# Deep recommendation tower in one core: tables behind the scratch write, later turns, tiled waits and a new order of the first layer's chunks

## The chip, the cores and the metric

One core of a Trainium2 chip. The metric is the device time of one execution in microseconds, the median of the runs; lower is better.

## The reference

512 samples with 50 categorical fields of 16 numbers each and 16 dense numbers. Each field has its own table (10 of 1,000 rows, 13 of 1,250, the rest of 12,500 or 125,000). The output is

```python
e = stack([tbl_f[ids[:, f]] for f in range(50)], axis=1)   # 512 x 50 x 16
z = all 1225 inner products e[b, i] . e[b, j], i < j
h = relu(concat([z, dense_ctx]) @ W_top1 + b_top1)         # 1241 -> 512
h = relu(h @ W_top2 + b_top2)                              # 512 -> 256
y = h @ W_top3                                             # 256 -> 1
```

## The kernel before, in words

**Rows of the tables.** 24 of the largest fields are gathered: GpSimd issues 96 indirect transfers (L343), six for each of 16 steps of 32 samples, in order, without a wait but for the row numbers. The other 26 fields are picked by matmul against one-hot vectors: 23 small ones (`SMALL`; two matmuls each in `main_part`, L422 and L423, for a high and a low fp32r part of the table) and three mid ones of 12 chunks each (`mid_part`, L450 and L452). Ids are split in a row number and a low part of three bits by VectorE, written to DRAM as bytes (the scratch write, L360) and read back broadcast to all partitions in loads of fields 2 to 5, 6 to 11 and so on (`load_ids`); fields 0 and 1 come by a short cut (`first_ids`, L351), split by VectorE (L819, L820). One-hots are made by VectorE (L852, even fields) and by ScalarE in two passes (L686, L690, odd fields). ScalarE casts each table part to its high half (L659), VectorE subtracts for the low half (L815). VectorE masks what two picks give (L833, `mask`), TensorE adds the masked rows up (`add_up`, L478) and ScalarE copies the sums (`place_sums`).

**Queues.** SP issues nearly all loads in the order of L349 to L406, and waits on the way: for the id split (L358), for the scratch write (L361), for the mid split (`qm_ready`, L378). ScalarE's queue has the first ids (pid), the mid ids, the constants and tables 0 and 1.

**Turns.** `turn_step(k)` (L492) transposes the gathered rows of step k in PSUM tile `tr`; it waits for the gathers of k and for the copy of the step before (`xt_ready`), which ScalarE makes in `place_left` (L697) at a fixed place of its own order.

**Steps.** After the picks, 16 steps: ScalarE (`lay_out`, L750) and VectorE (`spread`, L908) lay a step's rows out block by block, TensorE multiplies them (`multiply`, L592, L597, L603), ScalarE and VectorE take the products (`take`). For steps in `EARLY` the turn and the spread come one step or more ahead; for the others the turn stands right before the product. Each product waits for its own spread and for the takes of two steps before.

**Layers.** The first layer runs over chunks of steps 0-1, 2-3, 4-7, 8-11, 12-13, 14, 15 (`top1(c, start, stop)`, over 13 blocks of the 1,241 inputs; chunks 2 and 3 in three fp32r matmuls a block, L526 to L528, from parts that ScalarE and VectorE split off W1 in `split_w1`; the others in fp32, L519 and L515). ScalarE copies a chunk's sum (`copy_h1`, L758), TensorE transposes it (`turn`, L537), VectorE applies relu (`relu_h1`); the second layer (`top2`, L551), its bias and the last product (`last`) and the turn of the result (`turn_y`, `lay_y`) follow for groups of chunks. Where each piece stands between the steps is written out by hand in the dictionaries `middle` (ahead of the product or the take) and `after` (behind it) of each of the three engines (L630, L776, L973).

Of the kernel before, what the change touches and what calls it, by code (L numbers as in the profile page):

```python
# [33 lines left out]
LOW = 8  # L34
# [40 lines left out]
EARLY = range(1, 8)  # L75
# [94 lines left out]
def build(nc, table, idx, picked_ids, mid_ids, tabs_in, mids_in, const_in, rest_in, w1_in, w2_in, b2_in,  # L170
# [4 lines left out]
    with ExitStack() as ctx:  # L175
# [172 lines left out]
        def _(sp):  # L348
# [7 lines left out]
            load_tabs(2)  # L356
            load_tabs(3)
            sp.wait_ge(qh_ready, 1)  # L358
            small_bytes = scratch[:, 0:SMALL * BATCH]
            sp.dma_start(small_bytes.rearrange("a (p x) -> p a x", p=P), qh8[:, :, :]).then_inc(scratch_ready, 16)  # L360
            sp.wait_ge(scratch_ready, 16)  # L361
# [48 lines left out]
        def _(pe):  # L410
# [44 lines left out]
            def pick_pair(pair):  # L455
# [4 lines left out]
                for g in both:  # L460
                    if g >= SMALL:
                        mid_part(g - SMALL)
                        continue
                    main_part(g)
# [31 lines left out]
            def top1(c, start=0, stop=K1):  # L496
# [4 lines left out]
                if start == 0:  # L501
                    pe.wait_ge(z_a, whole_steps(CHUNKS[c][-1] + 1))
                    pe.wait_ge(z_b, CHUNKS[c][-1] + 1)
                    if 1 < c < len(CHUNKS) - 1:
                        pe.wait_ge(h1_copied, c)
# [3 lines left out]
                for k in range(start, stop):  # L509
# [12 lines left out]
                    for part in PIECES:  # L522
                        if k == part.start and c == SPLIT[0]:
                            pe.wait_ge(w1_lo_ready, part.stop)
# [88 lines left out]
            for pair in range(PICKED // 2 - 1):  # L613
# [3 lines left out]
                if pair in (5, 7, 9):  # L617
                    turn_step((pair - 5) // 2)
# [12 lines left out]
                      6: [(top1, 0, 8)], 8: [(turn, 0), (top1, 1, 8)], 10: [(top2, 0)], 11: [(top1, 2, 9, 12)],  # L631
                      12: [(top1, 3, 3, 6)], 13: [(top1, 3, 8, 11)], 14: [(top1, 4, 4, 8)],
                      15: [(turn, 4), (top1, 5, 0, 8)]}
            after = {0: [(turn_step, 6)], 4: [(turn_step, 7)], 6: [(top1, 1, 0, 4)], 7: [(top1, 1, 4, 8)],
                     8: [(top1, 2, 0, 4), (turn, 1)], 10: [(top1, 2, 4, 9), (turn_y, 0)],
                     11: [(top1, 2, 12), (turn, 2), (top1, 3, 0, 3)], 12: [(top2, 1), (top1, 3, 6, 8)],
                     13: [(top1, 3, 11), (turn_y, 1), (top1, 4, 0, 4), (turn, 3)], 14: [(top1, 4, 8), (top2, 2)],
                     15: [(top1, 5, 8), (turn_y, 2), (top1, 6, 0, 8), (turn, 5), (top1, 6, 8), (top2, 3, 0, 1),
                          (turn, 6), (top2, 3, 1), (top2_last,), (turn_y, 3), (row_of_last,)]}
# [10 lines left out]
        def _(act):  # L650
            act.dma_start(pid[:, :], picked_ids).then_inc(pid_here, 16)
            act.dma_start(mid[:, :], mid_ids).then_inc(mid_here, 16)
            act.dma_start(const[:, :], const_in).then_inc(const_here, 16)
            for i in range(2):
                act.dma_start(tabs[:, TAB_PARTS[i], :], tabs_in[:, TAB_PARTS[i], :]).then_inc(tabs_here[i], 16)

# [65 lines left out]
            for n in range(SMALL):  # L722
                if n == 19:
                    place_left(0)
# [8 lines left out]
            for n in range(SMALL, HOTS):  # L733
                m, c = divmod(n - SMALL, CHUNKS_OF)
                if n in (26, 30, 42, 54):
                    place_left([26, 30, 42, 54].index(n) + 1)
# [34 lines left out]
            def relu_h2t():  # L771
# [4 lines left out]
            after = {1: [(place_left, 6)], 2: [(split_w1, 0)], 3: [(split_w1, 1)], 4: [(split_w1, 2)],  # L776
                     5: [(place_left, 7), (split_w1, 3)], 6: [(copy_h1, 0), (split_w1, 4)], 7: [(split_w1, 5, 6, 7)],
                     8: [(copy_h1, 1), (split_w1, 8, 9, 10)], 9: [(split_w1, 11, 12)], 11: [(copy_h1, 2)], 13: [(copy_h1, 3)],
                     14: [(copy_h1, 4)], 15: [(copy_h1, 5), (copy_h1, 6), (relu_h2t,)]}
# [6 lines left out]
            for k in range(STEPS):  # L786
# [3 lines left out]
                if k + 1 in EARLY:  # L790
                    lay_out(k + 1)
                take(k)
# [4 lines left out]
        def _(dve):  # L797
# [8 lines left out]
            dve.wait_ge(mid_here, 16)  # L806
            nc.vector.tensor_scalar(qm32[:, 0, :], mid[:, :], 3, None, ALU.logical_shift_right).then_inc(mid_split, 1)
# [253 lines left out]
```

## Time and profile before

| | us |
|---|---|
| median of 3 runs | 158.88 |
| lowest, highest run | 157.16, 161.77 |
| the profiled execution's own time | 157.12 |
| its span (first to last instruction) | 155.3 |
| TensorE, VectorE, ScalarE, GpSimd busy | 133.8, 94.4, 78.7, 96.2 |

All times of the rows are counted from the start of the span. The execution's own time is 1.8 us longer than its span. In the page's slices a digit is a tenth of one fortieth of the span (3.9 us); PEclk is the granted TensorE clock in tenths.

### The profile page before, as it was taken

The numbers are of one execution on the slowest core, as the hardware profiler recorded it, in microseconds if no ns is written. First come the engines' busy times: TensorE is split into PE (matmuls) and PEld (weight loads), VectorE is DVE, ScalarE is ACT, GpSimd is POOL, SyncE is SP. The second block draws the span as 40 slices with busy tenths as digits, with TensorE's granted clock in tenths as the row PEclk, the third lists the DMA queues.
The fourth block names the chain that finished last, engine by engine and source line by source line (L and its number), as shares of the span: only waits on it lengthen the run. The fifth ranks groups of instructions, "written<-read, shape, count | busy, mean of one in ns | idle before, by whom it ended". The sixth has DMA issues, their size and how long they took to land.

```text
span 155.3 us, 4867 instructions
## 1 busy us (share of the span) xinstructions
PE 133.8 (86%) x2048; PEld 86.0 (55%) x2048; DVE 94.4 (61%) x229; ACT 78.7 (51%) x175; POOL 96.2 (62%) x100
## 2 busy tenths in 40 slices
PE   0093797969979999798999979599989998999994
PEld 0091444445566756495554537477767774555554
DVE  2366699669999990196998674763343330507152
ACT  2173898399566853196796653651423041324110
POOL 1777777777787877777777777777777770000000
PEclk9999699999999999999999999869999999999999
DMA  4939999699791000000000000000000000000000
GB/s 131 306 85 349 289 389 362 222 336 420 229 319 21 6 6 10 7 11 11 11 11 11 6 11 6 13 9 11 6 11 8 12 11 2 0 4 0 4 0 1
DMA packets 8951, 14.18 MB, mean 91 GB/s; under 512 B 3041, under 2 KB 5857, under 8 KB 8674
## 3 DMA queue, kind: packets, MB, share of 16 engines
q1 hardware_dynamic: 5138, 12.39, 23.0%
q0 software_dynamic: 3072, 0.79, 4.8%
q10 hardware_dynamic: 720, 0.70, 1.3%
q8 instruction: 16, 0.26, 0.7%
q14 instruction: 5, 0.04, 0.1%
HBM read 13.84 MB, written 0.03 MB: 89 GB/s over the span
## 4 chain that ended last, share of the span: by engine, by line
PE 76%; DMA 8%; DVE 8%; issue 4%; ACT 3%; ACTq 0%; DVEq 0%
PE h1p L519 9%; PE gram L592 7%; PE h2p L551 6%; PE gram L450 6%; PE h1p L526 5%; PE gram L452 5%; PE h1p L528 4%; PE h1p L527 4%; DMA scratch<-qh 4%; PE gram L422 4%; PE h2p L519 4%; PE tr L492 3%; DMA z<-scratch 3%; PE gram L597 3%; PE h1tp L537 3%
## 5 line engine op out<-in xcount | busy, mean ns | idle before, releaser
L343 POOL DMA_INDIRECT emb<-in_table,rows x96 | 95.9, 999 | 31.9 <-issue 28.9
L908 DVE TENSOR_SCALAR bd<-xt,const 128x200 f32<-128x200 f32 x80 | 22.2, 344 | 18.4 <-ACT xt L697 17.3
L833 DVE SCALAR_TENSOR_TENSOR masked<-z,const,gram 128x1024 f32<-128x1024 uint8 (+1 forms) x13 | 15.5, 1194 | 10.5 <-PE gram L435 9.3
L750 ACT ACTIVATE bd<-xt,const 128x200 f32<-128x200 f32 x48 | 18.6, 453 | 1.1 <-PE gram L603 0.2
L592 PE MATMUL gram<-bd,xt 128*32 128x80 f32 x512 | 16.4, 237 | 1.8 <-DVE bd L908 1.8
L592 PEld LDWEIGHTS gram<-bd,xt 128*32 128x32 f32 x512 | 12.1, 112 | 10.6 <-DVE bd L908 5.4
L519 PE MATMUL h1p<-w,z 128*64 128x512 f32 (+1 forms) x72 | 15.5, 604 | 1.2 <-ACT z L765 0.8
L690 ACT ACTIVATE onehot<-apart 128x512 fp32r<-128x512 f32 x20 | 12.6, 632 | 6.3 <-PE gram L452 4.9
L422 PE MATMUL gram<-onehot,hi 128*128 128x512 f32 x23 | 11.6, 505 | 4.2 <-DVE onehot L852 2.5
L697 ACT COPY xt<-tr 128x96 f32<-128x96 f32 x16 | 3.9, 242 | 22.4 <-PE tr L492 22.4
L597 PE MATMUL gram<-bd,xt 128*32 128x24 f32 (+1 forms) x512 | 14.6, 187 | 0.0
L597 PEld LDWEIGHTS gram<-bd,xt 128*32 128x32 f32 x512 | 13.9, 109 | 0.1
L610 PE MATMUL h2p<-const 128*128 128x128 f32 x32 | 5.8, 356 | 7.4 <-DMA const<-in_const 7.4
L526 PE MATMUL h1p<-w_hi,z_lo 128*128 128x512 f32 x26 | 11.2, 431 | 1.1 <-ACT h L758 1.1
L852 DVE TENSOR_SCALAR onehot<-qm,const 128x512 fp32r<-128x512 uint16 x27 | 11.3, 477 | 0.0
L450 PE MATMUL gram<-onehot,hi 128*128 128x512 f32 x24 | 10.0, 416 | 0.9 <-DVE onehot L852 0.9
L528 PE MATMUL h1p<-w_hi,z_hi 128*128 128x512 f32 x26 | 10.2, 394 | 0.0
L527 PE MATMUL h1p<-w_lo,z_hi 128*128 128x512 f32 x26 | 10.2, 392 | 0.0
L422 PEld LDWEIGHTS gram<-onehot,hi 128*128 128x128 f32 x23 | 4.9, 211 | 9.4 <-issue 4.1
L423 PE MATMUL gram<-onehot,lo 128*128 128x512 f32 x23 | 9.9, 431 | 0.0
L551 PE MATMUL h2p<-w,h1t 128*128 128x256 f32 (+1 forms) x32 | 9.5, 444 | 0.1
L840 DVE TENSOR_TENSOR w_lo<-w,w_hi 128x512 fp32r<-128x512 f32 x13 | 8.6, 694 | 1.7 <-ACT w_hi L717 1.3
(103 smaller groups left out, 233.8 us busy)
## 6 DMA issues: line engine op xcount, KB each, us to landing
bd<-in_mids SPq DMA_DIRECT2D x3, 768.0 KB, 6.5
emb<-in_table,rows POOLq DMA_INDIRECT x96, 2.4
z<-scratch SPq DMA_DIRECT2D x2, 768.0 KB, 6.3
w<-in_w SPq DMA_DIRECT2D x1, 1536.0 KB, 11.3
w<-in_w SPq DMA_DIRECT2D x1, 1280.0 KB, 8.6
w<-in_tabs SPq DMA_DIRECT2D x4, 256.0 KB, 5.9
w<-in_w SPq DMA_DIRECT2D x2, 512.0 KB, 3.6
z<-scratch SPq DMA_DIRECT2D x1, 640.0 KB, 7.6
```

The lines of the kernel that those rows point to most:

```text
L343: pool.indirect_dma_start(out=emb[:, k, u, h * DIM:(h + 1) * DIM], out_offset=None, in_=table[:, :], in_offset=bass.IndirectOffsetOnAxis(a ...
L422: nc.tensor.matmul(pick[:, g % 4, :], hi[:, g, :], onehot[:, g % NOH, :], start=True, stop=False)
L450: nc.tensor.matmul(pick[:, g % 4, :], mid_hi[m][:, c, :], onehot[:, n % NOH, :], start=c == 0, stop=False)
L519: mm = nc.tensor.matmul(h1_of[c][n * w:n * (w + 1), :], z_of(c)[:, k, :], w1[:, k, :], start=k < ways, stop=k + ways >= K1 - spare)
L526: nc.tensor.matmul(h1p[:, :], of_lo, w1_hi[:, k, :], start=k == 0, stop=False)
L527: nc.tensor.matmul(h1p[:, :], of_hi, w1_lo[:, k, :], start=False, stop=False)
L528: mm = nc.tensor.matmul(h1p[:, :], of_hi, w1_hi[:, k, :], start=False, stop=k == K1 - 1)
L551: mm = nc.tensor.matmul(h2p[0:n, 0:H2], h1t[:, i % 2, m, 0:n], w2[:, m, :], start=m == 0, stop=m == MS - 1)
L592: nc.tensor.matmul(pairs_at(k, b, QUAD * t)[:, :, 0:SET], xt[:, k, b, SET * t:SET * t + QUAD], moving[:, :, SET * t:SET * (t + 1)], start= ...
L597: nc.tensor.matmul(pairs_at(k, b, QUAD * q)[:, :, SET:SET + n], xt[:, k, b, SET * t:SET * t + QUAD], moving[:, :, SET * t + c:SET * t + c ...
L750: cp = nc.scalar.mul(bd[:, k % NBD, o, :, :], xt[:, k, :, 0:FIELDS], const[:, C_MASK + o:C_MASK + o + 1])
L908: cp = nc.vector.tensor_scalar(bd[:, k % NBD, o, :, :], xt[:, k, :, 0:FIELDS], const[:, C_MASK + o:C_MASK + o + 1], None, ALU.mult)
```

## The change

The scratch write is issued by SP ahead of table parts 2 and 3. On ScalarE's queue the mid ids' load moves behind constants and table part 0, and VectorE's split of them into its order at pick 1. In the picks, turns stand after pairs 7 and 9 (steps 0 and 1) and in mid part 0 (step 2) in place of pairs 5, 7 and 9, and ScalarE's copies of them later. Chunk 2 of the first layer waits for each residual tile of W1 by itself, and for the first copy only. Step 8 joins `EARLY`. The orders of all three engines in the steps are rewritten.

```diff
--- before.py
+++ after.py
@@ -72,7 +72,7 @@
 GATHERS = STEPS * PER_STEP_GATHERS
 
 
-EARLY = range(1, 8)
+EARLY = range(1, 9)
 WITH_ACT = 5
 H1, H2 = 512, 256
 MS = H1 // P
@@ -353,11 +353,11 @@
             def load_tabs(i):
                 sp.dma_start(tabs[:, TAB_PARTS[i], :], tabs_in[:, TAB_PARTS[i], :]).then_inc(tabs_here[i], 16)
 
-            load_tabs(2)
-            load_tabs(3)
             sp.wait_ge(qh_ready, 1)
             small_bytes = scratch[:, 0:SMALL * BATCH]
             sp.dma_start(small_bytes.rearrange("a (p x) -> p a x", p=P), qh8[:, :, :]).then_inc(scratch_ready, 16)
+            load_tabs(2)
+            load_tabs(3)
             sp.wait_ge(scratch_ready, 16)
             fields = scratch.rearrange("a (f b) -> a f b", b=BATCH)
             def load_ids(i):
@@ -459,7 +459,7 @@
                     pe.wait_ge(masked_ready, pair - 1)
                 for g in both:
                     if g >= SMALL:
-                        mid_part(g - SMALL)
+                        mid_part(g - SMALL, between={6: [(turn_step, 2)]})
                         continue
                     main_part(g)
                 if both[0] >= SHORTS:
@@ -502,7 +502,7 @@
                     pe.wait_ge(z_a, whole_steps(CHUNKS[c][-1] + 1))
                     pe.wait_ge(z_b, CHUNKS[c][-1] + 1)
                     if 1 < c < len(CHUNKS) - 1:
-                        pe.wait_ge(h1_copied, c)
+                        pe.wait_ge(h1_copied, 1 if c == 2 else c)
                 if c == 0 and start == 0:
                     for i in range(len(PIECES)):
                         pe.wait_ge(w1_here[i], 16)
@@ -519,9 +519,8 @@
                             mm = nc.tensor.matmul(h1_of[c][n * w:n * (w + 1), :], z_of(c)[:, k, :], w1[:, k, :],
                                                   start=k < ways, stop=k + ways >= K1 - spare)
                         continue
-                    for part in PIECES:
-                        if k == part.start and c == SPLIT[0]:
-                            pe.wait_ge(w1_lo_ready, part.stop)
+                    if c == SPLIT[0]:
+                        pe.wait_ge(w1_lo_ready, k + 1)
                     of_hi, of_lo = [part[:, SPLIT.index(c), k, :] for part in (z_hi, z_lo)]
                     nc.tensor.matmul(h1p[:, :], of_lo, w1_hi[:, k, :], start=k == 0, stop=False)
                     nc.tensor.matmul(h1p[:, :], of_hi, w1_lo[:, k, :], start=False, stop=False)
@@ -614,8 +613,8 @@
                 pick_pair(pair)
                 if pair % (PER // 2) == 0 and pair:
                     add_up(2 * pair // PER - 1)
-                if pair in (5, 7, 9):
-                    turn_step((pair - 5) // 2)
+                if pair in (7, 9):
+                    turn_step((pair - 7) // 2)
             turn_step(3)
             pe.wait_ge(masked_ready, PICKED // 2 - 2)
             mid_part(1)
@@ -628,15 +627,14 @@
             keep_busy(8)
 
             middle = {2: [(top1, 0, 0, 2)], 3: [(top1, 0, 2, 4)], 4: [(top1, 0, 4, 6)], 5: [(top1, 0, 6, 8)],
-                      6: [(top1, 0, 8)], 8: [(turn, 0), (top1, 1, 8)], 10: [(top2, 0)], 11: [(top1, 2, 9, 12)],
-                      12: [(top1, 3, 3, 6)], 13: [(top1, 3, 8, 11)], 14: [(top1, 4, 4, 8)],
-                      15: [(turn, 4), (top1, 5, 0, 8)]}
-            after = {0: [(turn_step, 6)], 4: [(turn_step, 7)], 6: [(top1, 1, 0, 4)], 7: [(top1, 1, 4, 8)],
-                     8: [(top1, 2, 0, 4), (turn, 1)], 10: [(top1, 2, 4, 9), (turn_y, 0)],
-                     11: [(top1, 2, 12), (turn, 2), (top1, 3, 0, 3)], 12: [(top2, 1), (top1, 3, 6, 8)],
-                     13: [(top1, 3, 11), (turn_y, 1), (top1, 4, 0, 4), (turn, 3)], 14: [(top1, 4, 8), (top2, 2)],
-                     15: [(top1, 5, 8), (turn_y, 2), (top1, 6, 0, 8), (turn, 5), (top1, 6, 8), (top2, 3, 0, 1),
-                          (turn, 6), (top2, 3, 1), (top2_last,), (turn_y, 3), (row_of_last,)]}
+                      6: [(top1, 0, 8)], 9: [(top1, 1, 8)], 10: [(top1, 2, 3, 6)], 11: [(top1, 2, 6, 9)],
+                      12: [(top1, 3, 0, 3)], 13: [(top1, 3, 6, 9)], 14: [(top1, 3, 11)], 15: [(top1, 4, 8)]}
+            after = {0: [(turn_step, 6)], 4: [(turn_step, 7)], 6: [(turn_step, 8), (top1, 1, 0, 4)],
+                     7: [(top1, 1, 4, 8), (turn, 0)], 9: [(top1, 2, 0, 3), (turn, 1)], 10: [(top2, 0)],
+                     11: [(turn_y, 0), (top1, 2, 9)], 12: [(turn, 2), (top1, 3, 3, 6)], 13: [(top2, 1), (top1, 3, 9, 11)],
+                     14: [(turn_y, 1), (top1, 4, 0, 4), (turn, 3), (top1, 4, 4, 8)],
+                     15: [(top2, 2), (turn, 4), (top1, 5), (turn_y, 2), (top1, 6, 0, 8), (turn, 5), (top1, 6, 8),
+                          (top2, 3, 0, 1), (turn, 6), (top2, 3, 1), (top2_last,), (turn_y, 3), (row_of_last,)]}
             for k in range(STEPS):
                 if k and k not in EARLY:
                     turn_step(k)
@@ -649,10 +647,11 @@
         @block.scalar
         def _(act):
             act.dma_start(pid[:, :], picked_ids).then_inc(pid_here, 16)
-            act.dma_start(mid[:, :], mid_ids).then_inc(mid_here, 16)
             act.dma_start(const[:, :], const_in).then_inc(const_here, 16)
             for i in range(2):
                 act.dma_start(tabs[:, TAB_PARTS[i], :], tabs_in[:, TAB_PARTS[i], :]).then_inc(tabs_here[i], 16)
+                if i == 0:
+                    act.dma_start(mid[:, :], mid_ids).then_inc(mid_here, 16)
 
             def tables(i):
                 act.wait_ge(tabs_here[i], 16)
@@ -720,8 +719,6 @@
             tables(1)
             act.wait_ge(const_here, 16)
             for n in range(SMALL):
-                if n == 19:
-                    place_left(0)
                 if n in ON_ACT:
                     one_hot(n)
                 if n in (1, 3, 5, 7, 9):
@@ -732,8 +729,8 @@
                     split_mid(0, (n - 17) // 2)
             for n in range(SMALL, HOTS):
                 m, c = divmod(n - SMALL, CHUNKS_OF)
-                if n in (26, 30, 42, 54):
-                    place_left([26, 30, 42, 54].index(n) + 1)
+                if n in (26, 30, 38, 42, 54):
+                    place_left([26, 30, 38, 42, 54].index(n))
                 if n in ON_ACT:
                     one_hot(n)
                     if m + 1 < MIDS:
@@ -773,10 +770,11 @@
                 act.wait_ge(h2t_ready, 2)
                 nc.scalar.activation(h2t[:, 1, :], h2t_of[1], ACT.Relu, bias=cols[:, 1:2]).then_inc(h2t_act, 1)
 
-            after = {1: [(place_left, 6)], 2: [(split_w1, 0)], 3: [(split_w1, 1)], 4: [(split_w1, 2)],
-                     5: [(place_left, 7), (split_w1, 3)], 6: [(copy_h1, 0), (split_w1, 4)], 7: [(split_w1, 5, 6, 7)],
-                     8: [(copy_h1, 1), (split_w1, 8, 9, 10)], 9: [(split_w1, 11, 12)], 11: [(copy_h1, 2)], 13: [(copy_h1, 3)],
-                     14: [(copy_h1, 4)], 15: [(copy_h1, 5), (copy_h1, 6), (relu_h2t,)]}
+            middle = {9: [(copy_h1, 1)], 14: [(copy_h1, 3)], 15: [(copy_h1, 4)]}
+            after = {1: [(place_left, 6), (split_w1, 0)], 2: [(split_w1, 1)], 3: [(split_w1, 2)], 4: [(split_w1, 3)],
+                     5: [(place_left, 7), (split_w1, 4)], 6: [(copy_h1, 0), (place_left, 8), (split_w1, 5, 6)],
+                     7: [(split_w1, 7)], 8: [(split_w1, 8)], 9: [(split_w1, 9, 10)], 10: [(split_w1, 11, 12)],
+                     11: [(copy_h1, 2)], 15: [(copy_h1, 5), (copy_h1, 6), (relu_h2t,)]}
             place_left(5)
             place_sums(3)
             place_sums(4)
@@ -789,6 +787,8 @@
                     lay_out(k)
                 if k + 1 in EARLY:
                     lay_out(k + 1)
+                for stage, *what in middle.get(k, []):
+                    stage(*what)
                 take(k)
                 for stage, *what in after.get(k, []):
                     stage(*what)
@@ -803,12 +803,14 @@
             nc.vector.tensor_scalar(qh32[:, 1, :], pid[:, :], LOW - 1, None, ALU.bitwise_and).then_inc(split, 1)
             dve.wait_ge(split, 2)
             nc.vector.tensor_copy(qh8[:, :, :], qh32[:, :, :]).then_inc(qh_ready, 1)
-            dve.wait_ge(mid_here, 16)
-            nc.vector.tensor_scalar(qm32[:, 0, :], mid[:, :], 3, None, ALU.logical_shift_right).then_inc(mid_split, 1)
-            nc.vector.tensor_scalar(qm32[:, 1, :], mid[:, :], LOW - 1, None, ALU.bitwise_and).then_inc(mid_split, 1)
-            dve.wait_ge(mid_split, 2)
-            nc.vector.tensor_copy(qm16[:, :], qm32[:, 0, :]).then_inc(qm_ready, 1)
-            nc.vector.tensor_copy(qm8[:, :], qm32[:, 1, :]).then_inc(qm_ready, 1)
+            def split_mid_ids():
+
+                dve.wait_ge(mid_here, 16)
+                nc.vector.tensor_scalar(qm32[:, 0, :], mid[:, :], 3, None, ALU.logical_shift_right).then_inc(mid_split, 1)
+                nc.vector.tensor_scalar(qm32[:, 1, :], mid[:, :], LOW - 1, None, ALU.bitwise_and).then_inc(mid_split, 1)
+                dve.wait_ge(mid_split, 2)
+                nc.vector.tensor_copy(qm16[:, :], qm32[:, 0, :]).then_inc(qm_ready, 1)
+                nc.vector.tensor_copy(qm8[:, :], qm32[:, 1, :]).then_inc(qm_ready, 1)
 
             def rest_of_tables(i):
                 dve.wait_ge(hi_ready, i + 1)
@@ -883,6 +885,7 @@
                 if g in (1, 3, 5, 7, 9, 11):
                     rest_of_tables(g // 2 + 1)
                 if g == 1:
+                    split_mid_ids()
                     mask(0)
                 if g >= SMALL - 3:
                     rest_of_mid(0, g - SMALL + 3)
@@ -970,11 +973,12 @@
                                                         split_at(z_hi, k, half).bitcast(fp32), ALU.subtract)
                 rest_of_z.then_inc(z_b, 1)
 
-            middle = {8: [(relu_h1, 0)], 9: [(relu_h1, 1)], 14: [(relu_h1, 3), (lay_y, 1)], 15: [(relu_h1, 4), (last, 2)]}
+            middle = {8: [(relu_h1, 0)], 10: [(relu_h1, 1)], 11: [(last, 0)]}
             after = {2: [(split_w1, 0)], 3: [(split_w1, 1)], 4: [(split_w1, 2)], 5: [(split_w1, 3)], 6: [(split_w1, 4)],
-                     7: [(split_w1, 5, 6, 7)], 8: [(split_w1, 8, 9, 10)], 9: [(split_w1, 11, 12)], 10: [(last, 0)],
-                     11: [(relu_h1, 2), (lay_y, 0)], 12: [(last, 1)],
-                     15: [(lay_y, 2), (relu_h1, 5), (relu_h1, 6), (last, 3), (relu_h2t,), (lay_y, 3, 4)]}
+                     7: [(split_w1, 5, 6)], 8: [(split_w1, 7)], 9: [(split_w1, 8, 9)], 10: [(split_w1, 10, 11, 12)],
+                     11: [(lay_y, 0)], 12: [(relu_h1, 2)], 13: [(last, 1)], 14: [(lay_y, 1), (relu_h1, 3)],
+                     15: [(last, 2), (relu_h1, 4), (lay_y, 2), (relu_h1, 5), (relu_h1, 6), (last, 3), (relu_h2t,),
+                          (lay_y, 3, 4)]}
             spread(0)
             for k in range(STEPS):
                 if k and k not in EARLY:
```

## Rows read from the trace of the kernel before

**Rows 1.** The page: busy time, and the granted clock in 40 slices.

```profile
PE 133.8 (86%) x2048; PEld 86.0 (55%) x2048; DVE 94.4 (61%) x229; ACT 78.7 (51%) x175; POOL 96.2 (62%) x100
...
PEclk9999699999999999999999999869999999999999
```

**Rows 2.** Windows: us, each engine's busy us (instructions), PEclk, DMA share, GB/s.

```profile
18.60:27.00 8.40, 6.75 (x60) 3.60 (x60) 8.40 (x13) 7.92 (x14) 6.50 (x7) 1.00 1.05 377
...
36.00:44.00 8.00, 7.14 (x64) 3.67 (x60) 8.00 (x15) 5.29 (x12) 6.48 (x6) 1.00 0.87 324
44.00:64.20 20.20, 20.11 (x160) 13.27 (x158) 13.73 (x30) 11.71 (x22) 15.63 (x16) 1.00 0.19 45
```

**Rows 3.** The chain that ended last, at its head: start us, us, what.

```profile
3.75 5.83 DMA scratch<-qh
9.59 4.58 DMA z<-scratch
```

**Rows 4.** DMA issues: out<-in, queue, kind, count, KB each, median us to landing.

```profile
masked<-in_picked_ids SPq DMA_DIRECT2D x1, 512.0 KB, 5.1
...
pid<-in_picked_ids ACTq DMA_DIRECT2D x1, 46.0 KB, 2.3
scratch<-qh SPq DMA_DIRECT2D x1, 23.0 KB, 5.8
mid<-in_mid_ids ACTq DMA_DIRECT2D x1, 8.0 KB, 5.3
```

**Rows 5.** Timeline at the head: start us, us, engine, line, operation, idle before.

```profile
7.12 0.17 DVE L811 CAST qm<-qm 128x16 uint8<-128x16 int32 x1
...
12.31 1.28 DVE L833 SCALAR_TENSOR_TENSOR masked<-masked,const,gram 128x1024 f32<-128x1024 int32 x1 [1.25 <-PE gram L423]
```

**Rows 6.** Timeline of the picks, 31 to 33 us.

```profile
31.12 0.63 ACT L690 ACTIVATE onehot<-apart 128x512 fp32r<-128x512 f32 x1
31.32 1.28 DVE L833 SCALAR_TENSOR_TENSOR masked<-z,const,gram 128x1024 f32<-128x1024 uint8 x1 [1.54 <-PE gram L435]
...
32.16 0.23 ACT L697 COPY xt<-tr 128x96 f32<-128x96 f32 x1
...
32.45 0.39 PE L492 MATMUL tr<-const,emb 32*32 32x32 f32 x24 [1.20 <-ACT xt L697]
```

**Rows 7.** TensorE's waits from 64 us to the end: us in total, times, longest.

```profile
PE gram L592 <- DVE bd L908: 1.8, 1, 1.8
PE h1p L526 <- ACT h L758: 1.1, 1, 1.1
...
PE h1tp L537 <- ACT h L758: 0.7, 1, 0.7
```

**Rows 8.** The chain in the steps: start us, us, what.

```profile
85.54 0.28 PE gram L592 x8
...
86.61 1.87 PE h2p L519 x8
...
97.54 1.45 DVE bd L908 x5
...
100.65 3.37 PE h2p L551 x8
...
109.37 0.43 PE h1p L526
109.80 0.23 PE h1p L527
...
120.67 1.92 PE h2p L551 x8
...
146.87 0.60 PE h1tp L537 x4
```

**Rows 9.** GpSimd's gathers: instructions (ns min/median/max, first and last start), landing.

```profile
L343 POOL DMA_INDIRECT emb<-in_table,rows x96: 940/944/1487, 3.4 to 127.4; - x96
...
DMA to landing us min/median/max: 2.2/2.4/6.9
```

## The prediction

> **What bounds the kernel now.** I read the page first: TensorE is busy 133.8 of 155.3 us, and its clock is low in two places, slice 4 and slices 25 and 26 [rows 1]. Then the windows: two kinds of stretch alternate in the picks. From 18.6 to 27 us and from 36 to 44 us VectorE is busy for the whole stretch (8.40 of 8.40 and 8.00 of 8.00 us); from 44 to 64.2 us TensorE is (20.11 of 20.20) [rows 2]. After 65 us TensorE carries everything, with few holes. So an edit is worth something in three places only: before VectorE's first full stretch, where TensorE waits for an engine that is itself behind, and in TensorE's holes after 65 us. The chain of waits gives the first place: at its head stand two transfers, the scratch write (3.75 us, 5.83 us long) and the ids' first load back (9.59, 4.58 us) [rows 3].
>
> **Part 1, the scratch write ahead of tables 2 and 3.** SP is ready for the write at 3.75 us in both versions, since it waits there for VectorE's split. What changes is what stands in SP's queue: 512 KB of tables now lie ahead of 23 KB of write, which takes 5.8 us to land, while a 46 KB load on an empty queue (pid) lands in 2.3 [rows 4]. Behind the change only the first ids (512 KB, issued at 1.2, 5.1 to landing, so there by 6.3 [rows 4]) are ahead. Ends: no gain (it lands with the same bytes at 9.6) and 9.58 − (3.75 + 2.3) = 3.5 us. I take 7.2, a gain of 2.4: after the first ids have landed, plus about 0.9 for the write's own packets. The load back then has both tables ahead of it (512 KB; the windows show DMA moving up to 377 GB/s, so 1.4 us [rows 2]), which partly fills the empty microsecond that a load starts with. I take 0.3 as lost: ids 2 to 5 arrive 2.1 us earlier, at 12.1.
>
> That isn't yet the gain: VectorE's first mask (12.31, 1.28 us [rows 5]) stands ahead of one-hot 2. It waits for pick 1, whose one-hot ScalarE makes behind table 1's cast. The mid ids' move behind table 0 frees ScalarE's queue (8 KB of mid ids took 5.3 us [rows 4]), so tables 0 and 1 come earlier; I take 0.8 us for the mask, less than for the ids. VectorE now has the four mid splits between (16 columns each; the last took 0.17 us [rows 5], so under 1 us in all), inside its wait for pick 1. One-hot 2 then starts at 12.8 instead of 14.19: 1.4 us. ScalarE, free of the mask, gains up to 2.1. I take 1.5 for the part, bounds 0 and 2.5. SP's wait for the mid splits (its qm_ready) moves from 7 to about 11 us and SP reaches it at 12.2, so it costs nothing; if the splits slip 1.5 us they begin to hold loads 3 and 4.
>
> **Part 2, turns later in the picks.** At 32.45 us TensorE sits 1.20 us for ScalarE's copy of step 0's rows (32.16), because turn 1 follows pair 7 while that copy stands late in ScalarE's order; VectorE had waited 1.54 us for pair 7 just before, and waits again for pair 8 [rows 6]. With turn 0 after pair 7 nothing is waited for, and one-hot 17 is ready at 31.75, so pair 8 starts 1.2 us earlier. Turn 1 after pair 9 needs the copy at n = 26, which in the trace of before is at the same point. VectorE is full until 44 us from there, so the time carries. Turn 2 in the middle of mid 0 takes the place of the one after pair 9. Bounds 0 and 1.5; I take 1.2. Both parts: 2.7 us.
>
> **Part 3, the steps' order.** TensorE's holes after 65 us that the new order addresses: 1.84 us at step 9, for the spread (turn, copy, then five products of 1.45 us); 1.11 us ahead of chunk 2, for chunk 1's copy; 0.68 us ahead of turn(2) [rows 7]; and about 0.6 at 129.4 for chunk 3's copy. Besides, the clock fell to its lower level (1.2 GHz) after the step 9 hole: top2(0) took 3.37 us where top2(1) takes 1.92 at the higher [rows 8], 1.45 lost. Sum 5.7 us. Top1(2) now waits for the first copy only, so 1.11 goes; step 8 is spread early and top1(1, 8) stands between turn 9 and product 9.
>
> What is late next? A step without early spread needs about 2.0 us from the start of its turn to its product (0.32 turn, 0.25 copy, 1.45 spread). The pieces placed between are nine fp32r matmuls, 0.43 + 8 × 0.23 = 2.3 us [rows 8], enough at steps 10, 11 and 13. At 9 it is the 1.87 us piece, but ScalarE and VectorE come to it late: product 8 ends at 90.4, then take 8, split 7 (0.69) and the spread end at 93.4, while TensorE is done at 92.6: 0.85 us of hole. At 12 chunk 3 waits for copy 2: 0.35. At 14 six matmuls (1.6 us) leave 0.15. Some 0.6 more go in restarts (a first matmul 0.43 for 0.23, three more groups) and in pieces of the tail that now follow one another. New holes 2.0 us; net 5.7 − 2.0 = 3.7 us.
>
> The same by a walk from product 7 (85.54 in before, 0.32 later with turn 8 ahead of it, 85.86) to turn 14: seven products at 1.07 (85.54 to 86.61), five turns of steps at 0.32, chunk 1's two pieces (1.87 each), three turns of chunks at 0.60, 72 fp32r matmuls in eight groups (72 × 0.233 + 8 × 0.2 = 18.4), top2 twice (3.9), turn_y (0.3), holes 1.2: 38.4, so turn 14 at about 124.2 [rows 8]. Turn 14 to turn 15: turn 0.32, six matmuls 1.6, hole 0.15, product 1.07, turn_y 0.3, top1(4, 0, 4) 2.4, turn(3) 0.6, top1(4, 4, 8) 1.87: 8.3. Turn 15 to turn(5): turn 0.32, 1.94, product 1.07, top2 1.92, turn(4) 0.6, top1(5) 2.8, turn_y 0.2, top1(6, 0, 8) 1.95: 10.8. So turn(5) at 143.3, where before has 146.87. 3.6, the same within rounding. Behind turn(5) both orders are the same.
>
> Residuals awaited by tile: all of piece 0 to 2 are ready before chunk 2 starts except the last; VectorE's 10, 11, 12 end at about 104, and tile 10 is needed at 107. Nothing either way; VectorE then reaches spread 11 at 104.0, done 105.5, just in time for product 11 at 105.6. Its cost if that slips is one for one.
>
> **The sum, and its floor.** 1.5 + 1.2 + 3.7 = 6.4 us. But GpSimd's gathers are not moved. The last of step 15 is issued at 127.4 and lands 2.4 later; a step's six take 6 × (0.94 + 0.30 between two) = 7.5 us [rows 9], so step 15 is there at 129.8, step 14 at 122.3, step 13 at 114.8. With part 3 alone turn 14 comes at 124.2, 1.9 us of slack (13: 2.1; 15: 2.6; 12: 2.7). Parts 1 and 2 ask for 2.7. So TensorE waits at turns 13 and 14 for 0.8 us together, which nothing fills, and the gain ends at 3.7 + 1.9 = 5.6 us. I take 5.5. The profiled execution took 157.12 us (span 155.3, 1.8 around it): 151.6. It was the lowest of the runs shown; their median is 1.8 higher. I put half of that on: 152.4.
>
> **Rivals.**
> (a) Forecast: all three parts, stopped by the gathers. 0.5. Own range 150.5 to 154.5.
> (b) The head gives nothing. For: the windows from 18.6 us show VectorE full and DMA at its top (377 GB/s), so a table or the mid ids may land later and hold it. Against: those loads are issued earlier too. Then part 3 with 0 to 1.2 of part 2: 3.7 + 0.6 = 4.3 us, 153.6 to 154. 0.2.
> (c) The clock falls anyway. For: TensorE's picks stand still between pick 1 (mask at 12.31 [rows 5]) and 14.7, and the low slice follows it [rows 1]; the new holes (0.85 at step 9, 0.8 by gathers) could bring one more. One such stretch costs 1.5, and if a head stretch lengthens, 1.5 more; with the gather floor in part hiding it: 5.5 − 2.5 = 3.0, 155. 0.15.
> (d) The ScalarE and VectorE work at steps 6 to 10 doesn't fit its places, and holes of over 1 us stay at 9, 11 and 12: 2 to 3 us of part 3 lost: 156 to 157, no change. 0.1.
> (e) Slower. The gathers become the bound of the second half, so whatever slows one of the 96 counts in full. They take 944 ns at the median but up to 1487, and their sum with the gaps is what sets 127.4 [rows 9]. Were all of them 60 ns longer, step 15 would land 5.8 us later, which eats the gain; from there it is slower. At +100 ns: 161. Against: VectorE's work is the same in kind and count. 0.05. The Trainium skill (SBUF — State Buffer, 'The "DVE blocks DMA" trap (SWDGE)') says that VectorE in its two-port mode keeps GpSimd from writing descriptors; by that rule a denser VectorE lengthens gathers, but the total of such ops stands, so the rule alone moves no sum here.
>
> **How the numbers follow.** A difference of under 2% (3.2 us) can't be told from none here, the runs of before spreading from 157.2 to 161.8. Under 155.7 by the median is faster: (a), (b) and two thirds of (c) and part of (d)'s good end, less some for doubt in the small terms: 0.75. Same 0.2, slower 0.05. Range 149.9 (no floor: 6.4 and a little) to 157.0 (one lost stretch and (d) together, or a high draw of runs).
>
> **What would show it.** Right: scratch written by 7 to 8 us; one-hot 2 before 13; no wait for a copy near 32 us; picks end near 62; the clock high about 100 us; no 1.8 us wait for the spread at step 9; waits of TensorE at turns 13 or 14 that end with a gather; span near 149.8. Wrong: the write still lands at 9 or later; TensorE not held by any gather while the span is above 152; a low clock stretch behind 90 us; gathers' mean over 1.03 us.

## The result, and the profile after

The changed kernel takes 152.29 us at the median of five runs (151.84 to 153.98), beside 158.62 (157.16 to 161.77) for the kernel before on the same chip: a ratio of 0.964, 95% interval 0.959 to 0.969, so 5.7 us less. A ratio, and each "us less" below, compares the fast runs alone (161.77 of before is a slow one), so it can differ from the distance of the two medians, here 6.3 us. The prediction was 152.4, faster. The profiled run is the longest of the five, 153.98 (span 152.2), where that of before was its shortest, so two rows of the two traces can lie closer together than the medians do: the profiled runs are only 3.1 us apart.

The page of the kernel after, and two of its groups:

```profile
span 152.2 us, 4867 instructions
PE 133.6 (88%) x2048; PEld 85.4 (56%) x2048; DVE 93.3 (61%) x229; ACT 78.2 (51%) x175; POOL 98.8 (65%) x100
...
PEclk9998579999999999999999999999999999999999
...
POOL 60%; issue 18%; PE 15%; DMA 3%; DVE 2%; POOLq 1%; ACT 0%
...
L343 POOL DMA_INDIRECT emb<-in_table,rows x96 | 98.6, 1027 | 31.9 <-issue 28.9
```

The chain that ended last now runs on GpSimd for 60% of the span. TensorE is no less busy than before (133.6 us beside 133.8 [rows 1]); what went is idle time and one of two low stretches of the clock, that of slices 25 and 26. The one at the head has grown from one slice to three (slices 3 to 5, counted from 0).

The head, from the timeline of 0 to 17 us (SPq rows are issues), and two rows of the DMA issues:

```profile
3.72 0.39 SPq L358 DMA_DIRECT2D scratch<-qh  x1
7.57 0.89 SPq L365 DMA_DIRECT2D z<-scratch  x2
11.11 1.28 DVE L835 SCALAR_TENSOR_TENSOR masked<-masked,const,gram 128x1024 f32<-128x1024 int32 x1 [1.69 <-PE gram L423]
12.31 0.48 DVE L854 TENSOR_SCALAR onehot<-z,const 128x512 fp32r<-128x512 uint8 x1
```

```profile
scratch<-qh SPq DMA_DIRECT2D x1, 23.0 KB, 3.8
mid<-in_mid_ids ACTq DMA_DIRECT2D x1, 8.0 KB, 4.7
```

The write is issued at the same time (3.72 us; 3.75 [rows 3]) and lands 2.0 us earlier (3.8 us beside 5.8 [rows 4]); the first mask starts at 11.11 beside 12.31 [rows 5], and one-hot 2 right behind it. By the Trainium skill (DMA: Bandwidth & Descriptors, "Queues, rings and completion order") each DMA engine takes turns between the queue rows by the packet, so the write's small packets would still take turns with those of ScalarE's queue. 3.8 us, well above the 2.3 of a load on an empty queue [rows 4], fit that, but no run shows the write without ScalarE's loads.

The end of the picks, the timeline of TensorE from 44 to 70 us. It begins the work behind the picks; the same row of before starts at 65.56:

```profile
63.55 2.05 PE L609 MATMUL h2p<-const 128*128 128x128 f32 x16
```

TensorE's waits (us in total, times, longest) behind 66 us, and the turns of steps 10 to 15 from its timeline:

```profile
PE tr L492 <- DMA emb<-in_table,rows: 3.7, 4, 1.1
PE gram L591 <- DVE bd L911: 0.8, 2, 0.6
```

```profile
95.20 0.39 PE L492 MATMUL tr<-const,emb 32*32 32x32 f32 x24
101.98 0.39 PE L492 MATMUL tr<-const,emb 32*32 32x32 f32 x24 [1.11 <-DMA emb<-in_table,rows]
109.83 0.39 PE L492 MATMUL tr<-const,emb 32*32 32x32 f32 x24 [1.05 <-DMA emb<-in_table,rows]
117.29 0.39 PE L492 MATMUL tr<-const,emb 32*32 32x32 f32 x24 [1.05 <-DMA emb<-in_table,rows]
124.79 0.39 PE L492 MATMUL tr<-const,emb 32*32 32x32 f32 x24 [0.45 <-DMA emb<-in_table,rows]
132.97 0.39 PE L492 MATMUL tr<-const,emb 32*32 32x32 f32 x24
```

The waits of before (spread, copies of h [rows 7]) are gone or small, and four turns in a row, 11 to 14, wait for a gather: 3.7 us in all. turn(5), behind which both orders are the same, comes at 143.72, where before had 146.87 [rows 8].

### The profile page after: what moved, and what is told of

It reads as the page before. It is cut to its first block, busy times and chain, and to the rows that moved or that the text cites. A ratio compares the mean times of both kernels' runs of the same rounds, so it can differ in the third digit from the quotient of the medians.

```text
span 152.2 us, 4867 instructions
## 1 busy us (share of the span) xinstructions
PE 133.6 (88%) x2048; PEld 85.4 (56%) x2048; DVE 93.3 (61%) x229; ACT 78.2 (51%) x175; POOL 98.8 (65%) x100
## 4 chain that ended last, share of the span: by engine, by line
POOL 60%; issue 18%; PE 15%; DMA 3%; DVE 2%; POOLq 1%; ACT 0%
POOL emb L343 60%; PE h1p L519 5%; PE h2p L550 3%; DMA emb<-in_table,rows 1%; PE h1tp L536 1%; DMA ids<-in_idx 1%; PE gram L519 1%; DVE bd L911 1%; PE gram L591 1%; POOLq L175 1%; PE tr L568 1%; PE gram L568 1%; PE tr L492 0%; DVE h1s L932 0%; PE h1p L515 0%
## 5 line engine op out<-in xcount | busy, mean ns | idle before, releaser
L343 POOL DMA_INDIRECT emb<-in_table,rows x96 | 98.6, 1027 | 31.9 <-issue 28.9
L911 DVE TENSOR_SCALAR bd<-xt,const 128x200 f32<-128x200 f32 x80 | 21.2, 332 | 13.7 <-ACT xt L696 12.7
L492 PEld LDWEIGHTS tr<-const,emb 32*32 32x32 f32 x384 | 4.7, 106 | 8.8 <-issue 8.0
L492 PE MATMUL tr<-const,emb 32*32 32x32 f32 x384 | 6.4, 194 | 3.7 <-DMA emb<-in_table,rows 3.7
```

Source lines behind the costliest of these rows:

```text
L343: pool.indirect_dma_start(out=emb[:, k, u, h * DIM:(h + 1) * DIM], out_offset=None, in_=table[:, :], in_offset=bass.IndirectOffsetOnAxis(a ...
L492: mm = nc.tensor.matmul(tr[own, QUAD * u:QUAD * (u + 1)], emb[own, k, u, :], const[own, C_ID + QUAD * q:C_ID + QUAD * (q + 1)], start=True ...
L911: cp = nc.vector.tensor_scalar(bd[:, k % NBD, o, :, :], xt[:, k, :, 0:FIELDS], const[:, C_MASK + o:C_MASK + o + 1], None, ALU.mult)
```

## The experiments

All were run in five rounds; ratios are to the kernel before on the same chip. Edits of the first four and of `b_extra_before` are described from the kernel before, the others from the kernel after.

### The parts by themselves

`a_head` is part 1 alone, `a_turn` part 2 alone, `a_picks` both, `a_order` part 3 alone (with `EARLY` to 9 and the waits by tile). The lines are those of the change; of the first two:

```diff
 a_head:
-            load_tabs(2)
-            load_tabs(3)
             sp.wait_ge(qh_ready, 1)
...
+            load_tabs(2)
+            load_tabs(3)
 a_turn:
-                if pair in (5, 7, 9):
-                    turn_step((pair - 5) // 2)
+                if pair in (7, 9):
+                    turn_step((pair - 7) // 2)
```

> The kernel before with part 1 alone (scratch write ahead of tables 2 and 3, mid ids behind table 0). Theory: the head gives about 1.5 us (the profile after shows one-hot 2 1.9 us earlier) and nothing in the old order of steps is near the gathers, so all of it reaches the end: ratio about 0.990. Rival: the low clock stretch behind it grows and the picks end at the same time: ratio 1.00.

> The kernel before with part 2 alone (later turns in the picks). Theory: the 1.2 us wait for the copy near 32 us goes and the picks end 1.2 us earlier, ratio about 0.992. Rival: VectorE is full from there on and gives it back, ratio 1.00.

> The kernel before with parts 1 and 2, the old order of steps kept. Theory: 2.7 us by the prediction, ratio 0.983; picks end 2.0 to 2.7 us earlier than 65.6; TensorE waits for no gather. Rival (head gives nothing): 0.993.

> The kernel before with part 3 alone (new order of the steps, step 8 spread ahead, waits by tile and for the first copy). Theory: 3.7 us less, ratio 0.976; no wait for a gather of over 0.5 us, since turn 14 comes 1.9 us after its gathers; no low clock behind 90 us. Rival (clock): the low stretch comes back and 1.5 us of the 3.7 are missing, 0.986.

| | median us | ratio, interval | us less | span |
|---|---|---|---|---|
| a_head | 156.64 | 0.987 (0.981 to 0.993) | 2.0 | 155.9 |
| a_turn | 156.14 | 0.988 (0.984 to 0.993) | 1.8 | 154.6 |
| a_picks | 155.37 | 0.980 (0.975 to 0.986) | 3.2 | 153.6 |
| a_order | 152.19 | 0.964 (0.957 to 0.971) | 5.7 | 150.3 |
| after | 152.29 | 0.964 (0.959 to 0.969) | 5.7 | 152.2 |

Each part gains by itself: all intervals lie below 1, though those of `a_head`, `a_turn` and `a_picks` are not clear of the 2% under which the prediction can't tell a change from none. But part 3 alone gains as much as the whole: 3.2 and 5.7 make 5.7, not 8.9. It was expected to give 3.7. In the profile of `a_head`, its slowest run, a low clock stretch in slices 8 and 9 follows and the picks end at 65.54, no earlier than in before: that one run looks like the rival of its expectation, and the gain of 2.0 rests on the times. The page of `a_order`, its waits of TensorE behind 66 us, and its turns:

```profile
PEclk9998699999999999999999999999999999999999
```

```profile
PE h1p L519 <- ACT z L763: 0.8, 1, 0.8
PE gram L591 <- DVE bd L909: 0.5, 1, 0.5
PE h1p L525 <- ACT h L756: 0.4, 1, 0.4
```

```profile
116.00 0.39 PE L492 MATMUL tr<-const,emb 32*32 32x32 f32 x24
122.99 0.39 PE L492 MATMUL tr<-const,emb 32*32 32x32 f32 x24
131.10 0.39 PE L492 MATMUL tr<-const,emb 32*32 32x32 f32 x24
```

No turn waits for a gather here, but turn 14 is at 122.99, 1.2 us before the 124.2 of the prediction's walk. Step 14's last gather is issued at 120.26 and takes some 2.4 us to land: 0.3 us of slack, where the prediction had 1.9. What parts 1 and 2 give on top has nowhere to go. The profiled run of the kernel after is even 1.9 us longer than this one (spans 152.2 and 150.3): step 14's last gather is issued 2.1 us later in it.

The waits of `a_picks`, in the same stretch:

```profile
PE gram L592 <- DVE bd L910: 3.2, 2, 1.9
PE h1p L526 <- ACT h L757: 1.1, 1, 1.1
PE h1p L519 <- ACT z L764: 0.8, 1, 0.8
PE h1tp L537 <- ACT h L757: 0.7, 1, 0.7
```

The old order's holes are all there, so there was room for the earlier picks. Its picks end at 63.97 in the profile, 1.6 us before those of before, where 2.0 to 2.7 had been expected.

### Do the gathers hold it? Two more, and six fewer

`b_extra_before` and `b_extra_after` put two gathers at the head of GpSimd's order, into a tile that nothing reads, with a semaphore of their own. `b_fewer_after` leaves out the six gathers of step 0, and turn 0 reads the rows of step 1 in their place, so step 0's results are those of wrong rows; nothing else is left out.

```diff
 b_extra_before, b_extra_after:
+            for n in range(2):
+                pool.indirect_dma_start(
+                    out=spare[:, n * DIM:(n + 1) * DIM], out_offset=None, in_=table[:, :],
+                    in_offset=bass.IndirectOffsetOnAxis(ap=rows[:, n:n + 1], axis=0)).then_inc(spared, 16)
...
 b_fewer_after:
-            for k in range(STEPS):
+            for k in range(1, STEPS):
...
-                pe.wait_ge(gathered[k], 16 * PER_STEP_GATHERS)
+                pe.wait_ge(gathered[max(k, 1)], 16 * PER_STEP_GATHERS)
```

> The kernel before with two gathers more at the head of GpSimd's order, into a tile of their own, so that all 96 come 2.5 us later. Gather theory: the old order has 7 us of slack or more at every turn from 9 on, so the time stays: ratio 1.00. Rival (TensorE bound, gathers hidden in both): also 1.00.

> The changed kernel with the same two gathers more. Gather theory: nearly all of the 2.5 us shows: 2.0 to 2.5 us slower than the changed kernel, ratio to before 0.978 to 0.980, and waits of TensorE at turns 11 to 14 of 6 us or more in all. Rival (TensorE bound): as the changed kernel, 0.964.

> The changed kernel without the six gathers of step 0, whose turn reads the rows of step 1 (so step 0 is computed from the rows of step 1); all other gathers land 7.5 us earlier. Gather theory: the waits for gathers (3.7 us in the profiled execution) go; by the prediction's sum (6.4 against 5.5) 0.9 us come back, by the profile up to 3: ratio 0.945 to 0.958. Rival (TensorE bound): 0.964.

Two gathers are 2 × (0.94 + 0.30) = 2.5 us [rows 9]. On the kernel before they cost nothing: ratio 1.003 (0.999 to 1.006). On the kernel after the ratio goes from 0.964 to 0.983 (0.979 to 0.987), 3.0 us; within the intervals that is all of the shift. Its profile shows the waits for gathers at turns 11 to 14 grow less than expected, to 4.3 us (first fence) where 6 or more had been expected; it ran with the last gather issued only 1.6 us later than in the profile of after. Without six gathers the ratio is 0.946 (0.942 to 0.950), 2.9 us less than after, and TensorE waits for no gather. The waits of `b_fewer_after` behind 64 us, and the gathers' own row:

```profile
PE tr L498 <- DMA emb<-in_table,rows: 4.3, 4, 1.9
```

```profile
PE h1p L519 <- ACT z L762: 0.8, 1, 0.8
PE gram L591 <- DVE bd L911: 0.6, 1, 0.6
PE h1p L525 <- ACT h L755: 0.4, 1, 0.4
```

```profile
L343 POOL DMA_INDIRECT emb<-in_table,rows x90: 940/944/1486, 3.5 to 120.4; - x90
```

So the gathers are a floor: the time can't fall below what they allow. The floor takes 2.9 us, and without it the three parts come to 5.7 + 2.9 = 8.6 us, within the intervals the 8.9 that they gave one by one. (The same six were not left out of the kernel before.) Put the other way, the gathers are hidden in the kernel before and are the bound of the kernel after.

### A better order under the floor

`v2` moves work of the first and second layers forward, ahead of turns 11 to 15 (blocks of chunks 2, 3 and 4, turn(2), turn(3), and the second layer's group 2), so that TensorE has something to do while the gathers land; `v3` is `v2` with turn_y(0) behind the last block of chunk 2, and turn(3) behind product 14.

```diff
 v2, in TensorE's orders (the other engines follow):
-                      6: [(top1, 0, 8)], 9: [(top1, 1, 8)], 10: [(top1, 2, 3, 6)], 11: [(top1, 2, 6, 9)],
-                      12: [(top1, 3, 0, 3)], 13: [(top1, 3, 6, 9)], 14: [(top1, 3, 11)], 15: [(top1, 4, 8)]}
+                      6: [(top1, 0, 8)], 9: [(top1, 1, 8)], 10: [(top1, 2, 3, 6)], 11: [(top1, 2, 8, 11)],
+                      12: [(top1, 3, 2, 5)], 13: [(top1, 3, 7, 10)], 14: [(top1, 4, 0, 4)], 15: [(top1, 4, 8)]}
```

> The changed kernel with work put ahead of turns 11 to 15, where TensorE waits for gathers: chunk 2 and 3 pieces, turn 2 and 3 of the chunks, top2 of group 2 ahead of turn 15. Gather theory: the end hangs on the last gather plus what TensorE still has to do behind turn 15, and that is now 1.95 us (top2) less: 1.5 to 2.5 us faster than the changed kernel, ratio 0.950 to 0.955. Rival (TensorE bound, order indifferent): 0.964.

> The reordered version with the two holes ahead of turns of chunks 2 and 3 (0.67 and 0.36 us in its profile) closed: turn_y ahead of turn 2, turn 3 behind product 14. Theory: 0.3 to 0.6 us faster than the first reordered version, 151.3, ratio 0.955. Rival: a gather wait takes their place, 0.9585.

`v2`: 151.79 us, ratio 0.959 (0.954 to 0.963). I had expected 0.950 to 0.955, 1.5 to 2.5 us less than after; it missed. No turn waits for a gather, so the 3.7 us of waits are gone, but the moved pieces now wait for copies of h (first fence), and the gain over after is 0.8 us by the ratios. From profile to profile it is 2.4 us (spans 149.8 and 152.2), but that of after is its longest run. `v3`: 151.25 us (150.56 to 152.22), ratio 0.960 (0.955 to 0.965), where 0.955 had been expected. Turn 14 waits again (second fence, `v3`), the rival that its expectation names: a wait for a gather takes the place of the two holes.

```profile
PE h1tp L536 <- ACT h L755: 1.0, 2, 0.7
```

```profile
PE tr L492 <- DMA emb<-in_table,rows: 1.4, 1, 1.4
```

`v3` has the lowest median of all whole kernels, but the kernel before was faster beside it too (158.04 us); by the ratios `v2` and `v3` are alike, 0.6 to 0.8 us under after, and both intervals overlap with after's. A gain of half a microsecond to one is likely and isn't settled.

### The waits for W1's residuals

`c_tile` goes back to one wait for each piece of the residuals, in the kernel after.

```diff
-                    if c == SPLIT[0]:
-                        pe.wait_ge(w1_lo_ready, k + 1)
+                    for part in PIECES:
+                        if k == part.start and c == SPLIT[0]:
+                            pe.wait_ge(w1_lo_ready, part.stop)
```

> The changed kernel with the waits for W1 residuals by piece again (piece 1 waits for tile 7, piece 2 for tile 13). Theory: all residuals are ready by 104 us less 2 to 3 us and chunk 2 reaches piece 2 behind that, so nothing: ratio 0.964. Rival: piece 2 begins at tile 7, inside the group ahead of product 11, before VectorE is through with tile 12; then TensorE waits 1 us or more there, in part swallowed by the gather wait ahead: up to 0.970.

152.57 us (152.33 to 153.91), ratio 0.968 (0.964 to 0.972): no difference that the intervals tell apart, and in its profile TensorE waits for no residual. The waits by tile were priced at nothing, and nothing is what shows.

### What holds a gather

In the timeline of the kernel after, some gathers take over 1.4 us, at one pace with VectorE. GpSimd's row and VectorE's, from 41 to 53 us (rows of GpSimd first, then the subtractions of VectorE, each of two tiles in SBUF):

```profile
40.50 1.03 POOL L343 DMA_INDIRECT emb<-in_table,rows  x1 [0.30 <-issue]
41.84 1.49 POOL L343 DMA_INDIRECT emb<-in_table,rows  x1 [0.30 <-issue]
43.63 1.49 POOL L343 DMA_INDIRECT emb<-in_table,rows  x1 [0.30 <-issue]
45.42 0.94 POOL L343 DMA_INDIRECT emb<-in_table,rows  x1 [0.30 <-issue]
...
51.17 1.89 POOL L343 DMA_INDIRECT emb<-in_table,rows  x1 [0.30 <-issue]
```

```profile
41.72 0.69 DVE L871 TENSOR_TENSOR own_lo<-bd,own_hi 128x512 fp32r<-128x512 f32 x1
...
43.51 0.70 DVE L871 TENSOR_TENSOR own_lo<-bd,own_hi 128x512 fp32r<-128x512 f32 x1
...
51.06 0.69 DVE L871 TENSOR_TENSOR lo<-bd,hi 128x512 fp32r<-128x512 f32 x1
```

Each gather of 1.49 us or more shown here starts 0.1 us behind the start of a subtraction; that of 45.42 starts beside none and takes 0.94. Subtractions aren't the only operations beside which a gather is long: two that start beside a one-hot of VectorE, at 54.61 and 56.16 us, take 1.25 and 1.19. `d_two` and `d_one` add 15 operations of the same length to VectorE, three behind each take from step 9 to 13: subtractions of two tiles in SBUF, or sums over one tile, into a tile that nothing reads.

```diff
 d_two:
+                    nc.vector.tensor_tensor(spare[:, :], w1[:, 0, :], w1[:, 1, :], ALU.subtract).then_inc(loaded, 1)
 d_one:
+                    nc.vector.tensor_reduce(spare[:, 0:1], w1[:, 0, :], AX.X, ALU.add).then_inc(loaded, 1)
 both:
+                if k in (9, 10, 11, 12, 13):
+                    load(3)
```

> The changed kernel with three more VectorE operations after the take of each of steps 9 to 13 (15 in all): a subtraction of two SBUF operands, 128x512, into a tile of their own. Lock theory: a gather that starts while VectorE reads two SBUF operands is held until that is over; in the profile after, some 29 such operations go with 8 us of gather time above 96 x 0.94, so 15 more add 3 to 5 us to the last gather's issue and most of that to the end: ratio to before 0.98 to 0.99. Rival (GpSimd's times have nothing to do with VectorE's operands): gathers as in the changed kernel, ratio 0.964 or, where VectorE itself becomes late, a little above, the same as in the run with one operand.

> The same 15 places, the same input size, but one SBUF operand (a sum over 512 elements to one column). Lock theory: no gather is held by them, the last issue stays near 127 to 130 us, ratio 0.964 to 0.968. Rival: as with two operands, whatever that shows.

The operations take 691 and 685 ns at the median. A stretch of `d_two`'s timeline, then one of `d_one`'s:

```profile
113.08 0.94 POOL L345 DMA_INDIRECT emb<-in_table,rows  x1 [0.30 <-issue]
...
114.23 2.13 DVE L990 TENSOR_TENSOR spare<-w 128x512 f32<-128x512 f32 x3
114.33 1.39 POOL L345 DMA_INDIRECT emb<-in_table,rows  x1 [0.30 <-issue]
...
116.03 1.15 POOL L345 DMA_INDIRECT emb<-in_table,rows  x1 [0.30 <-issue]
```

```profile
112.58 0.94 POOL L345 DMA_INDIRECT emb<-in_table,rows  x1 [0.30 <-issue]
112.78 2.11 DVE L990 TENSOR_REDUCE spare<-w 128x1 f32<-128x512 f32 x3
...
113.83 0.94 POOL L345 DMA_INDIRECT emb<-in_table,rows  x1 [0.30 <-issue]
```

The gathers that start under the added subtractions take 0.94 to 1.39 us, 0.2 us above 0.94 on average, those under the sums 0.94 or 0.95. So the kind of operation counts, not VectorE's being busy; whether it is the second input or the 512 columns written, these two runs don't tell apart. The price is small: over all gathers that start after 60 us, the time above 944 ns each adds up to 2.4 us in `d_two`, 1.4 in `d_one` and 1.1 in after. I had expected 3 to 5 us of the subtractions. The times, 153.86 us (151.92 to 154.63; ratio 0.973, 0.966 to 0.979) and 152.98 (152.63 to 153.16; 0.970, 0.966 to 0.975), don't tell the two apart; both are somewhat above after's, and `d_two` stays under the 0.98 to 0.99 expected, `d_one` just above its 0.964 to 0.968. The Trainium skill (SBUF — State Buffer, "SBUF: two separate sides") says that VectorE and GpSimd share a pair of ports which either holds for a whole instruction, and that an operation of VectorE with two inputs in SBUF takes it, too, against an operation of GpSimd that reads SBUF. By that rule the sums would hold nothing; the traces agree (0.94 or 0.95 us).

## Why the prediction was right, and where it wasn't

The time was right (152.4 against 152.29) and so was the mechanism: three parts that gain, cut off by gathers that the change doesn't touch. The sizes of two terms were off, by 2 us each, and cancelled: that the time fits to 0.1 us is luck.

**Part 1, 1.5 us.** 2.0 alone (interval 1.1 to 3.0), within its bounds. In the profile of after the write landed at 7.5 against 7.2, the mask came 1.2 us earlier against 0.8, and one-hot 2 started at 12.31 against 12.8; in that of `a_head` one-hot 2 starts at 13.19.

**Part 2, 1.2 us.** 1.8 alone, above its upper bound of 1.5, though its interval (0.984 to 0.993, 1.1 to 2.6 us) reaches to 1.2. The wait for the copy near 32 us is gone. For both, 2.7 was forecast and the ratio gives 3.2, but the profiles only 1.6 (`a_picks`) and 2.0 us (after) at the end of the picks. What lies between goes with the clock. Of the 14 runs of before that the ratio of `a_picks` counts, seven had a mean granted clock of 0.974 to 0.978 and took 157.2 to 158.4 us; six were at 0.957 to 0.967 and took 158.2 to 159.5. All of `a_picks` were at 0.978 or above, at 154.5 to 155.5. At the same clock the gain is some 2 us; the rest of the 3.2 goes with a lower clock, which before has more often. The picks were forecast to end near 62 us and end at 63.55.

**Part 3, 3.7 us.** This is one of the two terms that were mis-sized: 5.7 by the ratio, and 5.0 from profile to profile at turn(5) (141.85 in `a_order` against 146.87; the profile of before is its shortest run). 0.34 of the 5.0 stands already at the end of the picks (65.22 against 65.56), which this edit doesn't touch. The walk gave 143.3, with 1.2 us too much by turn 14. 0.4 of it is its start, product 7 at 85.42 and not 85.86. The rest is many small terms, each a little high: the eight groups of matmuls took 18.1 us and not 18.4, top2 twice 3.6 and not 3.9, three turns of chunks 1.5 and not 1.8, and the new holes 1.0 and not 1.2 (0.55 at step 9 for 0.85, 0.45 at step 12 for 0.35). The hole at step 14 measured 0.13 for 0.15.

**The floor.** The forecast let it take 0.9 us (6.4 to 5.5); it took 2.9. This is the other mis-sized term. For one thing the slack behind part 3 was 0.3 us and not 1.9: turn 14 came 1.2 us earlier than in the walk, its gathers 0.4 later (120.26 in `a_order`). For another, with the new picks the gathers came later still: the last of step 14 is issued at 122.39 in after, 119.90 in before. Only two waits (turns 13 and 14, 0.8 us) were forecast; there were four and 3.7 us. Without the floor the gain would have been 8.6 us instead of the 6.4 forecast; 2.2 too little there and 2.0 too little of floor leave the total where it was.

**The clock.** The stretch at 100 us is gone, which the forecast counted for 1.45 us, as caused by the hole at step 9. Neither holds as it stands. The hole alone doesn't bring the stretch: `a_turn` and `a_picks` have it still, 1.9 us long, and no low slice behind 27 us (first fence, the page of `a_picks`), and after has four waits of up to 1.1 us and none either; before, `a_head` and `b_extra_before` have both. And the stretch cost little. From product 9 to product 10 before takes 4.9 us (99.04 to 103.95) with top2(0) at the lower clock. `a_picks`, in the same order, has top2(0) at the higher one and takes 4.7 (97.51 to 102.22), since product 10 then waits 1.33 us for its spread (second fence, `a_picks`; third, before):

```profile
PEclk9999569999999999999999999999999999999999
```

```profile
98.90 1.99 PE L551 MATMUL h2p<-w,h1t 128*128 128x256 f32 x8
102.22 0.35 PE L592 MATMUL gram<-bd,xt 128*32 128x80 f32 x8 [1.33 <-DVE bd L910]
```

```profile
103.95 0.35 PE L592 MATMUL gram<-bd,xt 128*32 128x80 f32 x8
```

So of the 1.45 us some 0.2 were the clock's; behind them stood a second wait for a spread, which the prediction's list of holes lacks and which the new order closes as well. Every profile but that of `v3` has a low stretch in the picks too, with or without part 1; in `v3` the picks end at 62.61. What brings these stretches on stays open. In after's five runs the mean clock was 0.977 to 0.998. The prediction put on 0.8 us for the distance from profile to median; the changed kernel's own lowest and median runs lie 0.45 us apart, where those of before lie 1.5.

**The rivals.** (b) falls by `a_head`, (d) by the waits. (c) came in half: behind 90 us the clock stays high, but the stretch at the head grew in the profile, and the picks ended 1.5 us later than forecast. (e), the gathers as the bound, had its mechanism: they are 28 ns longer on average (1027 beside 999), not 100, which costs 2.6 us at the last one. In the profiles the last issue is at 126.8 to 127.8 us in the kernels with the old turns in the picks and at 127.8 to 130.1 in those with the new (gathers left out or added set off at 1.24 us each). That fits gathers that fall beside other operations of VectorE when the picks are shifted; it wasn't shown by an experiment of its own. One of the prediction's signs of being wrong was TensorE held by no gather while the span is above 152; the span is 152.2, but it is held by four.

## What to carry to other kernels

Before the gains of several edits are added, ask how much slack there is to the engine that nobody yet waits for, at the point where each gain would arrive; here 5.7 and 3.2 us together gave 5.7. The test for such a floor is cheap: add a little to the hidden engine, or take some off it, in both kernels. When a step-by-step walk adds up many rounded terms, expect it to be off by as much as the slack that it is compared with, and carry both ends through to the floor. And before a slow piece is counted as a loss, look at what the next one would have waited for without it.

## What was not expected of the hardware

- An indirect gather takes 0.94 us to issue, and up to 1.49 or 1.89 where it starts beside a VectorE subtraction of two tiles in SBUF; beside a sum over one tile it stays at 0.94. The time above 0.94 us each, added up over the 96 gathers, was 5.1 us in the profile of before and 7.9 in that of after, with the same VectorE work.
- The mean granted clock of one and the same kernel (before, 17 runs) on one chip ran from 0.936 to 0.989, and its time from 157.2 to 162.4 us. A profile shows one draw of this.
- A low clock stretch need not cost what the slowed matmuls lose: at 100 us in before they lost 1.45 us, and the next product started only some 0.2 us later for it.
